# A graph network and a mixture of experts on one core: new hand-overs between stages, and a second pass in products of 256 columns

## What was changed

It has these parts. First stage: the row pairs of x are taken in another order; 7 pairs are projected ahead of the batches of keys and 6 inside them (before: 12 ahead). Merged stage: one buffer of two tiles, read in quarters of the source blocks, each refilled when its products are done; one product takes 256 columns (two tiles), and a pair's products are issued in two halves with other work between them; the record loop's load is the first one behind the table store. The sums of a unit go to the output itself, the counts of the experts, the zero rows of expert 0 and the split of the down matrices of experts 0 and 1 move into this stage. Routed stage: the matrices of expert e+2 are split behind the units of expert e, the row weighting of a unit is issued ahead of the next unit's GELUs, and the rows are added to the output itself, so that the copy from the buffer of sums to the output is gone. In the dense stage the table load of the padding loop moves, and the adjacency store of tile 0 comes ahead of its gather's end.

```diff
         at_turned_end = turned.at
-        pairs_of = [range(k, min(k + 2, NB)) for k in range(0, NB, 2)]
+        WIDE0, WIDE1 = (at_g - at_z) // (D * 4) // 2 * 2, -(-(at_dis_end - at_z) // (D * 4)) // 2 * 2
+        WIDE1 += 2 * ((WIDE1 * D * 4) < at_dis_end - at_z)
+        order = [*range(WIDE0, WIDE1), *range(WIDE0), *range(WIDE1, NB)]
+        pairs_of = [order[k:k + 2] for k in range(0, NB, 2)]
         NPAIR = len(pairs_of)
-        PRE = 12
+        FIRST, PRE = 7, 13
+        assert all(b == a + 1 for a, b in pairs_of[:-1]) and WIDE0 + 2 * PRE <= WIDE1
...
                 pe.wait_ge(s_oh, 1)
                 histogram(0, SMP // 2)
-                row_pairs(3, 4)
                 pe.wait_ge(s_oh, 2)
                 histogram(SMP // 2, SMP).then_inc(s_hist, 1)
                 pe.wait_ge(s_hc, 1)
...
@@ -604,6 +621,12 @@
                             pe.wait_ge(s_w1, b + 1)
                         elif a == 4:
                             pe.wait_ge(s_w2, b + 1)
+                        k = FIRST + b
+                        if a == 2 and k < PRE:
+                            has_x(pe, pairs_of[k])
+                            if k > FIRST:
+                                pe.wait_ge(s_pc, k)
+                            turn(pe, k).then_inc(s_pt, 1)
                         if b >= 1 and a < 5:
...
+                        pe.wait_ge(s_pc, k + 1)
+                        if k > FIRST:
+                            pe.wait_ge(s_pk, k)
+                        project(pe, k).then_inc(s_pp, 1)
                 pe.wait_ge(s_cov, NBATCH)
...
@@ -660,6 +691,7 @@
                     pool.tensor_scalar(self.idx[:, :], self.parts[:, 1:2], float(P), self.parts[:, 0:1], ALU.mult, ALU.add).then_inc(self.s_idx, 1)
                     pool.wait_ge(self.s_idx, t + 1)
                     pool.sem_inc(s_mark, 1)
+                    pool.wait_ge(s_stored, 16)
                     pool.indirect_dma_start(out=self.msg[:, :], out_offset=None, in_=self.table,
                                             in_offset=bass.IndirectOffsetOnAxis(ap=self.idx[:, 0:1], axis=0)).then_inc(self.s_msg, 16)
 
...
+                tile_out(0)
+                sp.wait_ge(m1.s_msg, 16)
+                for t in range(1, NB):
                     tile_out(t)
...
 
             @block.sync
             def _(sp):
-                def adjacency(t):
-                    for a, (p, q) in enumerate(((0, HB2), (HB2, NB))):
-                        if t >= 2:
-                            sp.wait_ge(s_sp, 2 * (t - 2) + a + 1)
-                        sp.dma_start(A[t % 2][:, p:q, :], adj_dram[t].rearrange("p (h d) -> p h d", d=P)[:, p:q, :]).then_inc(s_ld[t % 2][a], 16)
+                def adjacency(v):
+                    for a, (p, q) in enumerate(quarters):
+                        if v >= 1:
+                            sp.wait_ge(s_sp, 4 * (v - 1) + a + 1)
+                        for j, t in enumerate(tiles(v)):
+                            sp.dma_start(Apair[:, j, p:q, :], adj_dram[t].rearrange("p (h d) -> p h d", d=P)[:, p:q, :]).then_inc(s_ld[a], 16)
 
                 def rows_in(v):
                     if v >= XRING:
@@ -1185,61 +1229,60 @@
                 def sums_out(v):
                     sp.wait_ge(sh.s_yd, v + 2)
                     n = len(tiles(v))
-                    sp.dma_start(acc_dram[v * UT:v * UT + n * P, :].rearrange("(h p) d -> p h d", p=P), x1[:, v % XRING, 0:n, :]).then_inc(s_acc[v % XRING], 16)
+                    if n == 2:
+                        sp.dma_start(out[v * UT:v * UT + n * P, :].rearrange("(h p) d -> p h d", p=P), x1[:, v % XRING, 0:n, :]).then_inc(s_acc[v % XRING], 16)
+                    else:
+                        sp.dma_start(out[v * UT:N, :], x1[0:N - v * UT, v % XRING, 0, :]).then_inc(s_acc[v % XRING], 16)
                 sp.dma_start(g2_dram.rearrange("(b p) c -> p b c", p=P), g2[:, :, :]).then_inc(s_st2, 16)
+                m2.load(sp)
+                sp.wait_ge(s_st2, 16)
                 adjacency(0)
                 sp.dma_start(raws[0][0][:, :, :], w1s.rearrange("(k p) f -> p k f", p=P)).then_inc(s_raw, 16)
                 sp.dma_start(raws[0][1][:, :, :], w2s.rearrange("(k p) d -> p k d", p=P)).then_inc(s_raw, 16)
-                adjacency(1)
                 rows_in(0)
-                sp.wait_ge(s_st2, 16)
-                m2.load(sp)
                 for n in range(NU + 3):
-                    if 2 * n + 2 < NB:
...
-                for k in range(XRING):
-                    sp.wait_ge(s_acc[k], 16 * len(range(k, NU, XRING)))
 
             @block.tensor
             def _(pe):
-                def multiply(t):
-
-                    if t >= 1:
-                        pe.wait_ge(s_pz, t)
-                    o = summed
-                    for a, (p, q) in enumerate(((0, HB2), (HB2, NB))):
-                        pe.wait_ge(s_ld[t % 2][a], 16 * (t // 2 + 1))
-                        for hb in range(p, q):
-                            last = pe.matmul(o[L * (hb % 4):L * (hb % 4) + L, :], g2[:, hb, :], A[t % 2][:, hb, :], start=(hb < 4), stop=True,
-                                             skip_group_check=True)
-                        if a == 0:
-                            last.then_inc(s_sp, 1)
-                    if t == 0:
+                def multiply(v, part):
+
+                    if v >= 1 and part == 0:
+                        pe.wait_ge(s_pz, v)
+                    if v == 0 and part == 0:
                         half_sums(pe, m2, bank[7])
                         pe.wait_ge(m2.s_used, m2.tiles(pe) + 1)
-                    for h in range(2):
-                        last = pe.matmul(o[0:L, h * P2:(h + 1) * P2], ident[:, h * H:h * H + L], GT[:, t, :],
-                                         start=False, stop=True, skip_group_check=True)
+                    o, m = summed, len(tiles(v))
+                    for a, (p, q) in list(enumerate(quarters))[2 * part:2 * part + 2]:
+                        pe.wait_ge(s_ld[a], 16 * (tiles(v)[-1] + 1))
+                        for hb in range(p, q):
+                            last = pe.matmul(o[L * (hb % 4):L * (hb % 4) + L, 0:wide(v)], g2[:, hb, :], Apair[:, 0:m, hb, :], start=(hb < 4), stop=True,
+                                             skip_group_check=True)
+                        if a < 3:
+                            last.then_inc(s_sp, 1)
+                    if part == 0:
+                        return
+                    for j, t in enumerate(tiles(v)):
+                        for h in range(2):
+                            last = pe.matmul(o[0:L, j * P + h * P2:j * P + (h + 1) * P2], ident[:, h * H:h * H + L], GT[:, t, :],
+                                             start=False, stop=True, skip_group_check=True)
                     last.then_inc(s_sp, 1)
 
-                def fold_sums(t):
-                    pe.wait_ge(s_pz, t + 1)
-                    if t >= 1:
-                        pe.wait_ge(s_zs, t)
-                    if t >= 2:
-                        pe.wait_ge(s_dr, t // 2)
-                    pe.matmul(folded[group(t), place_of(t)], fold[:, :], pz[:, t % 2, :], start=True, stop=True, skip_group_check=True).then_inc(s_z, 1)
+                def fold_sums(v):
+                    pe.wait_ge(s_pz, v + 1)
+                    if v >= 1:
+                        pe.wait_ge(s_zs, v)
+                        pe.wait_ge(s_dr, v)
+                    pe.matmul(folded[group(v), 0:wide(v)], fold[:, :], pz[:, 0:wide(v)], start=True, stop=True, skip_group_check=True).then_inc(s_z, 1)
 
                 pe.wait_ge(s_bias, 32)
...
                         pe.matmul(pos_ps[:, 0:w], tri[:, :], both[:, v2 % 2, :, :].rearrange("p j e -> p (j e)")[:, 0:w], start=True, stop=False)
                         pe.matmul(pos_ps[:, 0:w], ones[:, :], accb[:, v2 % 2, :, :].rearrange("p j e -> p (j e)")[:, 0:w],
                                   start=False, stop=True).then_inc(s_pos, 1)
+                        if v2 == NU - 1:
+                            pe.wait_ge(s_both, NU + 1)
...
                             act.wait_ge(s_const, 2)
+                        if v2 == NU - 1:
+                            act.wait_ge(s_sp, 4 * NU)
+                            for e in range(2):
+                                act.wait_ge(s_rin[e], 32)
+                                act.activation(w2r[:, e, UPPER, :, :], raws[e][1][:, :, :], ACT.Copy).then_inc(s_w2u, 1)
                         sh.gelu(act, v2, NE, wide(v2))
...
+                    v.tensor_tensor(z0[group(u), 0:w], folded[group(u), 0:w], disQ[group(u), u // 4, 0:w], ALU.mult).then_inc(s_zs, 1)
+                def lower_part(q):
+                    f = slice(q * KQ, (q + 1) * KQ)
+                    for e in range(2):
+                        v.wait_ge(s_w2u, e + 1)
+                        v.tensor_tensor(w2r[:, e, LOWER, f, :], raws[e][1][:, f, :], w2r[:, e, UPPER, f, :].bitcast(f32), ALU.subtract).then_inc(s_w2l, 1)
...
@@ -1468,6 +1541,7 @@
```

(120 more changed lines are left out.)

248 lines of the change are left out of this document (127 added, 121 removed).

## The program it belongs to

```python
def gcn_conv(x, src, dst, ew, W, b):
    deg = segment_sum(ew, dst); dis = where(deg > 0, rsqrt(deg), 0)
    norm = dis[src] * ew * dis[dst]
    return segment_sum(norm[:, None] * (x @ W)[src], dst) + b
# x = x + gnn(layernorm(x)); W1 256x64, W2 64x32, Wd1 32x64, Wd2 64x256
h = relu(gcn_conv(x, src, dst, ew, W1, b1)); z = relu(gcn_conv(h, src, dst, ew, W2, b2))
x_hat = sigmoid(relu(z @ Wd1 + bd1) @ Wd2 + bd2)
# x = x + ffn(layernorm(x)); shared and 8 private FFNs, 256 -> 1024 -> 256
shared = gelu(x @ W1s + b1s) @ W2s + b2s
mask = the two largest of softmax(x @ Wr), scaled to the sum 1
priv = gelu(x @ W1p[e] + b1p[e]) @ W2p[e] + b2p[e]   # all e
out = shared + sum over e of mask[e] * priv[e]
```

## The kernel as it stood

| what | us |
|---|---|
| median of 3 runs (2154.66 to 2159.0) | 2158.62 |
| the profiled execution's own time | 2154.11 |
| its span | 2152.4 |
| busy in the span: TensorE (PE) | 1952.0 (91%) |
| busy: VectorE (DVE) | 1346.4 (63%) |
| busy: ScalarE (ACT) | 1016.7 (47%) |
| 4802 matmul records of the second pass (L1224), busy | 155.7 |
| shared FFN, up L1040 and down L1051, busy | 157.2 and 149.1 |
| PE busy in 280 to 800 us (dense) | 520.00 of 520 |
| PE busy in 800 to 860 us (dense to merged) | 20.96 of 60 |
| PE busy in 1100 to 1200 us (merged) | 96.84 of 100 |
| DMA in 1100 to 1200 us | share 0.88, 329 GB/s |
| PE busy in 1500 to 2090 us (routed) | 573.26 of 590 |

### One profiled run, no edit

The page is one execution under the profiler, slowest core; times in us unless marked ns, Lnnn a source line. Parts: engine busy times, 40 slices in busy tenths (PEclk is TensorE's granted clock), DMA queues, the critical chain, the costliest instruction groups (busy, mean ns, idle before and its releaser), DMA issues. The chain is left out here.

```text
span 2152.4 us, 59474 instructions
## 1 busy us (share of the span) xinstructions
PE 1952.0 (91%) x25367; PEld 1864.6 (87%) x25367; DVE 1346.4 (63%) x2693; ACT 1016.7 (47%) x1910; POOL 365.6 (17%) x326
## 2 busy tenths in 40 slices
PE   6488999999999992899999999878999999999994
PEld 6388999999999992799999999878999999999994
DVE  6888999999999971444444444444444544444442
ACT  3764555555555540343343343335555555554542
POOL 3200000000000000121221221215222333332221
PEclk9599999999999996999999999978999999999997
DMA  7264555555555557999888888414233333232225
GB/s 249 61 233 182 233 234 240 234 241 241 241 241 241 241 241 257 409 408 342 323 329 338 328 328 327 158 33 116 44 70 59 81 86 78 47 81 47 42 47 139
DMA packets 108554, 423.57 MB, mean 197 GB/s; under 512 B 23498, under 2 KB 80346, under 8 KB 89310
## 3 DMA queue, kind: packets, MB, share of 16 engines
q1 hardware_dynamic: 74509, 370.40, 44.5%
q0 software_dynamic: 26432, 47.57, 10.2%
q10 hardware_dynamic: 7408, 2.58, 0.5%
HBM read 222.52 MB, written 204.38 MB: 198 GB/s over the span
## 5 line engine op out<-in xcount | busy, mean ns | idle before, releaser
L850 ACT ACTIVATE adj<-psum,evict_scale 128x784 f32<-128x784 f32 x392 | 338.1, 912 | 307.2 <-PE psum L899 306.0
L764 DVE TENSOR_TENSOR key_weight<-eq_high,weights 128x3136 f16<-128x3136 f16 x196 | 349.6, 1783 | 0.1
L899 PE MATMUL psum<-key_weight,eq_low 128*128 128x98 f16 x6272 | 341.6, 211 | 7.2 <-DVE key_weight L764 7.2
L899 PEld LDWEIGHTS psum<-key_weight,eq_low 128*128 128x128 f16 x6272 | 314.6, 98 | 36.2 <-issue 24.0
L1051 PE MATMUL psum<-w_parts,h_parts_routed 128*128 128x256 f32 x2544 | 322.4, 287 | 15.6 <-DVE h_parts_routed L1069 15.6
L1051 PEld LDWEIGHTS psum<-w_parts,h_parts_routed 128*128 128x128 f32 x2544 | 312.6, 194 | 17.0 <-DVE h_parts_routed L1069 17.0
L1040 PE MATMUL psum<-x_parts_routed,w_parts 128*128 128x256 f32 x2544 | 317.5, 285 | 3.3 <-DVE x_parts_routed L1696 3.3
L1040 PEld LDWEIGHTS psum<-x_parts_routed,w_parts 128*128 128x128 f32 x2544 | 312.5, 194 | 3.9 <-DVE x_parts_routed L1696 3.9
L929 PE MATMUL psum<-adj,g 128*64 128x128 f32 x4802 | 313.6, 276 | 0.2 <-issue 0.2
L929 PEld LDWEIGHTS psum<-adj,g 128*64 128x64 f32 x4802 | 278.5, 137 | 6.5 <-issue 0.3
L1069 DVE TENSOR_TENSOR h_parts_routed<-gelu_out_routed,h_parts_routed 128x512 fp32r<-128x512 f32 x212 | 146.3, 693 | 219.5 <-ACT h_parts_routed L1063 219.4
(11 more groups left out here) (287 smaller groups left out, 1906.2 us busy)
## 6 DMA issues: line engine op xcount, KB each, us to landing
adjacency<-adj SPq DMA_DIRECT2D x49, 3136.0 KB, 10.7
adj<-adjacency SPq DMA_DIRECT2D x49, 1600.0 KB, 10.2
adj<-adjacency SPq DMA_DIRECT2D x49, 1536.0 KB, 7.2
xin<-expert_rows SPq DMA_DIRECT2D x54, 260.0 KB, 2.6
x<-in_x_dram SPq DMA_DIRECT2D x24, 256.0 KB, 10.5
result_sums<-x SPq DMA_DIRECT2D x24, 256.0 KB, 3.1
raw_up<-in_L_ffn_W1p_dram POOLq DMA_DIRECT2D x6, 1024.0 KB, 5.4
raw_down<-in_L_ffn_W2p_dram POOLq DMA_DIRECT2D x6, 1024.0 KB, 8.2
```

The costliest lines, as they stand in the source:

```text
L764: v.tensor_tensor(KW[b][:, :, :, :, :], eqhi[b][:, :, :, :].unsqueeze(1).broadcast_to([P, 4, g8, NB, 2]), w, ALU.mult).then_inc(s_key, 1)
L850: act.activation(o, sums_of.rearrange("p b (k h) -> p h b k", h=NB), ACT.Copy, scale=evs[:, :]).then_inc(s_ev, 1)
L899: last = pe.matmul(o, eqlo[b][:, q, :, r], KW[b][:, 2 * w:2 * w + 2, q, :, r], start=(w == 0), stop=(w == 1))
```

## Timing with the edit

Faster: a run takes 3.0% less time than it did.

| kernel | median, us | runs | ratio to before, 95% interval |
|---|---|---|---|
| before | 2156.64 | 2151.49 to 2159.0 (4) | 1 |
| changed | 2091.78 | 2086.27 to 2095.33 (4) | 0.9700 (0.9677 to 0.9723) |

The account below looks back on a forecast made before the run. The prediction took TensorE to bound every long stage, with gains mostly where it stands still between them. Terms of 20, 13, 7, 28, 8 and 4 us sum to 80 us, giving 2078 us, range 2054 to 2106.

Parts of the forecast that it names:

- The expert boundaries: Routed stage: seven boundaries lose 2.6 us or more each, one about 16; of some 38 us, 28 come back.
- a boundary "of about 16 us": Routed stage: one expert boundary loses about 16 us, with a load of xin that took 8.56.
- The end: End of the kernel: the last copy, issued at 2130.51 with the span ending at 2152.4, is gone, giving 20 us.
- nothing replaces it: End of the kernel: no other work takes the place of the dropped last copy, so 20 us are gained.
- The start of the merged stage: TensorE's 17.38 us wait for the padding loop's gather shrinks as its load goes first; gain 13 us.
- reading without a tile ahead "costs nothing": Merged stage's second pass: a pair's 6.4 MB load takes 16 us at 400 GB/s, within a 22.7 us period.
- The products of 256 columns: Merged stage's second pass: halving the records saves about 0.4 us per pair, 8 us with its waits.
- fixed cost of 13 ns per matmul record: Second pass: 13 ns per record, estimated from other products' widths and shared by four groups; halving records saves about 0.4 us per pair.
- Merged to routed: Between these stages TensorE has nothing from 1443.92 to 1457.23; work moved ahead of the barrier gains 7 us.
- work taken ahead of the barrier: Merged to routed: zero rows, counts and half of the splits move ahead of the barrier, gaining 7 us.
- The first stage: First stage of the kernel: a gain of about 4 us.
- The rival that I named: Single-buffer refills land late, 5 us for each of 25 pairs; padding stall stays; near 2200 us; chance of slower 0.04.

## Review

### Why the prediction was right and where it was not

The forecast was 2078 us, 80 us less; the change took 64.9 us. The direction and the two large terms hold, and the time lies in the range. Part of that is luck: the terms named in the forecast came to 56.1 us of the 80 in the traces, and 7.4 us came from a place that it did not name.

**The main cause of the outcome** is that TensorE no longer stands still between experts and at the end, which is 43.8 of the 63.5 us between the two traces. The routed stage went from 662.3 to 635.4 us, and the stretch behind the last down product from 30.3 to 13.3 us. With ScalarE's row weighting put back behind the GELUs alone, the six waits of the expert boundaries came back at 2.52 us each and the kernel took 2111.61 us, 19.8 us more than the changed kernel (19.2 us in the routed stage of the traces); with the copy at the end put back alone it took 2109.85 us, 18.1 us more (17.3 us behind the last down product).

**The expert boundaries, forecast 28 us, measured 26.9.** The size holds, partly by two readings that cancel. I counted 38 us of loss by a boundary "of about 16 us", which I took from a gap in the chain of waits between two products that were not neighbours; the timeline shows there the common 2.60 us and then 1.1 us for the load of rows. The true loss was 28.9 us (662.3 less 53 periods of 11.95), and nearly all came back, with no stall by shared queues. Making only the up split wait for the last down product cost 1.00 us at each boundary and 8.1 us in all, and the rest of the 19.8 us, 11.7, hangs on the weighting's place: ahead of the splits it made both wait for the last down product, its bias and its own 0.9 us. The 7 us of the 26.9 that ScalarE's order does not account for are, by the trace, the first boundary (1.76 us of waiting and 1.5 us of slower products), two more slow products, and the load of rows; no run isolates them.

**The end, forecast 20 us, measured 16.9.** The step that missed is "nothing replaces it". In both kernels SyncE goes on when the last scatter has landed, 2.3 us behind its issue, and GpSimd's sequencer then closes the stage with a drain of 4.68 us. Before, this drain ran beside the copy, which took 21.9 us to the end of the span; in the changed kernel nothing hides it: it runs from 2084.0 to 2088.7 and SyncE waits 5.0 us there, with the span ending at 2088.9. 21.9 less 5.0 is the 16.9 measured.

**The start of the merged stage, forecast 13 us, measured 5.0.** Here the step failed that reading without a tile ahead "costs nothing". It was worked out for the steady period, 16 us of loads in 22.7, and there it holds: behind the first 100 us of the stage TensorE waits for adjacency only once, 1.9 us. It does not hold for the first three pairs, where TensorE has little but the pass to do and waits 15.2 us for quarters of tiles. With the records' load alone put back behind the adjacency loads the first shared up product came 82.0 us behind the stage's first store, against 72.1 in the changed kernel and 77.1 before: the earlier records give 9.9 us, and 4.9 are lost again. The waits for quarters put these down to the missing buffer; no run puts that buffer back.

**The products of 256 columns, forecast 8 us with their waits, measured 6.7 us over 21 units and 4.2 lost behind them.** The step that failed is the fixed cost of 13 ns per matmul record, which fewer and wider products were to save. The pass has half the records and is busy for 163.0 us against 155.7. With two products of 128 columns in place of each of 256 the kernel took 2090.7 us and the period stayed at 22.39 us; 50 records of 256 took 3.21 us and 100 of 128 took 3.24, so the fixed cost is under 1 ns per record (0.03 us over 50 more records). I had it from products that do not share the array in four groups of 32 columns. The Trainium skill, page "TensorE: Matmul & The Clock Gate", section "Back-to-back issue gap", has an isolated gap of N/2.4 + 2.5 ns at the higher clock; the measured figure agrees with a fixed part that small, and not with 13 ns. What shortened the period from 22.72 to 22.39 us lies around the pass: by the rows, a pair has one fold of its partial sums and not two (0.41 us before, between the down product and the decoder), and TensorE waits 0.38 us for the counts in place of 0.80, against 0.3 us more of the pass; that was read and not tried. The 4.2 us behind it are the other side of the same pairing: the last tile's fold, which used to run behind a down product, now stands right ahead of the decoder's product, and TensorE waits 2.60 us there for the decoder's input; the down product behind that wait took 7.48 us in place of 6.00, at a granted clock of 0.77 in place of 1.00. The up products next to it were slow in both kernels (7.34 and 7.89 us before, 7.49 and 8.00 now).

**Merged to routed, forecast 7 us, measured 3.1.** The step that failed is that work taken ahead of the barrier, the point that all engines must reach before the next stage, brings the barrier forward. By the rows, GpSimd holds it. The drain with which its sequencer closes the stage took 8.16 us before and ended at 1447.8; it takes 8.32 us now and ends at 1431.5; and in both it begins some 6 us behind the issue of the last scatter of rows. So the barrier opens 19.0 us behind the start of the last shared up product in both (1429.28 to 1448.3 us, and 1412.73 to 1431.7), though VectorE, with the counts moved ahead, is now done 5.9 us ahead of the drain's end (before, both ended together at 1447.8). What was won lies behind the barrier: from there to the first routed up product it was 11.6 us and is 8.5. With the zero rows of the first expert alone put back behind the barrier it was 11.4 us again, of which 0.5 us came back as the barrier opened 18.5 us behind the last up product. Neither those rows nor the last store hold the barrier: with the zero rows put back VectorE's last instruction lay 6.7 us ahead of the next stage's first split, with the last store of 128 rows in place of 106 it was 7.4 us, and 7.1 in the changed kernel. What the drain waits for is open, and no run shortens it.

**Not in the forecast: 7.4 us in the dense stage.** I named the padding loop of the merged stage only. The one of the dense stage gained as well: TensorE's wait for its gathered message fell from 9.11 to 1.83 us, as GpSimd issues the gather at 147.97 us and not at 161.74. The change touches three things there (the row order that frees the region of the wide scale factors, the wait ahead of the gather, and the adjacency stores behind tile 0); no run takes them apart, so which of them did it stays open. The rows show the way it went: GpSimd waits for the store of the table that it gathers from, which was issued at 140.75 us and took 18.1 us to land before, and is issued at 137.23 and has landed by 147.97 now, with the 3.2 MB load of the scale factors issued 12.6 us earlier (113.10 and not 125.67). The first stage gave 1.7 us of the 4 forecast: it ends 3.2 us sooner (103.17 to 100.02), and half of it is lost again by the first product for layer one in the dense stage; why is not shown.

The rival that I named, a pass that waits for its refills in each of 25 pairs, did not come about: those waits are 17.0 us in all, and 15.2 of them lie in the first 100 us of the stage.

### What to carry to other kernels

On an engine that serves two chains, put the work that the next stretch needs (here the split of the next matrices) ahead of the work that only drains the last one (the row weighting): the order alone was worth 19.8 us at six boundaries. Before giving up a buffer, look at the start and the end of the stage, where the other work that hides the loads isn't there, and not at its steady period alone. Price a narrower or wider product from rows of that same product's form, not from others. Before work is moved ahead of a barrier, or a last copy is dropped, look for the instruction that ends last on each engine's sequencer there: here it was GpSimd's drain both times, and it hid from the view of waits.

### What the runs showed of the hardware that was not expected

- A wait of 2.6 us of TensorE cost 1.5 us more when the granted clock fell behind it, and that was not so each time: 3 of 6 such products took 7.43 to 7.51 us in place of 6.02 in the kernel before, 1 of 6 with the weighting put back, none of 6 behind waits of 1.00 us. The Trainium skill, page "TensorE: Matmul & The Clock Gate", section "What's actually happening", says that the gate lets the clock be either 1.2 or 2.4 GHz; the window that reads 0.80 agrees if it is a mean of stretches at both.
- A store of 106 rows of 1 KB kept about a tenth of the DMA engines busy for some 3 us, a store of 128 rows was through in under 1 us. The Trainium skill, page "DMA: Bandwidth & Descriptors", section "Why a DMA increments its semaphore by 16 and not by 1", says that the number of engines is the largest up to 16 that divides the slowest dimension of both sides: for 106 that is 2 of 16, and the trace agrees.
- In four column groups of 32 wider products were no cheaper: 3.21 us for 50 records of 256 columns, 3.24 us for 100 of 128 in the same place, and 3.02 us for 98 of 128 in the kernel before.
- GpSimd's sequencer closed the merged stage with a drain of 8.16 to 8.32 us and the routed one with 4.68 us, in the kernel before, in the changed one and in its variants, with or without zero rows to scatter and with or without a copy beside it.
